# The Newton step of the inverse norms, on GpSimd instead of VectorE

**Profile.** How to read it: one execution, slowest core, us unless ns; L and a number is a source line. 1 busy time by engine, 2 the same in 40 slices (tenths; PEclk the granted TensorE clock), 3 DMA queues, 4 the chain that set the end, 5 groups by cost and what they waited for, 6 DMA issues and landing times.

```text
span 1725.3 us, 60692 instructions
## 1 busy us (share of the span) xinstructions
PE 1473.8 (85%) x23132; PEld 1063.4 (62%) x23132; DVE 1343.9 (78%) x3798; ACT 1366.6 (79%) x4375; POOL 1183.8 (69%) x1238
## 2 busy tenths in 40 slices
PE   4687889898989989889998988998998989898773
PEld 3364666666666666666666666666666666665552
DVE  4667878788888878798887888888787888877552
ACT  3366788887979888797988889798988879788671
POOL 2365767678686767877676787867677786768363
PEclk8699999999999999999999999999999999999996
DMA  3001011021111112110111112011111211111201
GB/s 118 23 15 29 21 27 42 21 57 27 41 27 27 48 33 51 27 48 21 26 48 36 48 27 50 22 31 41 36 48 27 57 27 35 23 30 44 48 17 37
DMA packets 93247, 62.97 MB, mean 36 GB/s; under 512 B 42868, under 2 KB 77856, under 8 KB 92960
## 3 DMA queue, kind: packets, MB, share of 16 engines
q1 hardware_dynamic: 92960, 59.09, 14.1%
HBM read 12.92 MB, written 8.39 MB: 12 GB/s over the span
## 4 chain that ended last, share of the span: by engine, by line
PE 38%; DVE 22%; ACT 19%; issue 11%; POOL 8%; DMA 1%; SPq 1%; POOLq 0%; ACTq 0%; DVEq 0%
ACT probs L977 7%; PE bank L731 6%; PE bank L840 3%; DVE s_low L1213 3%; PE bank L796 3%; PE bank L698 3%; PE bank L745 3%; PE bank L765 3%; DVE qk_sum L1171 2%; DVE qk_tmp L1201 2%; DVE qk_rows L1197 2%; PE bank L807 2%; POOL probs L1405 2%; DVE qk_step L1182 2%; PE bank L677 2%
## 5 line engine op out<-in xcount | busy, mean ns | idle before, releaser
L1392 POOL TENSOR_TENSOR qk_rows<-qk_rows,qk_tmp 128x512 f32<-128x512 f32 x256 | 325.7, 1272 | 113.6 <-DVE qk_tmp L1201 113.5
L977 ACT ACTIVATE probs<-bank,s_low 128x128 f32<-128x128 f32 x1024 | 360.7, 390 | 13.6 <-DVE s_low L1213 13.2
L1405 POOL TENSOR_TENSOR probs<-probs,s_rden 128x512 f32<-128x512 f32 x256 | 261.3, 1042 | 138.3 <-DVE s_rden L1222 138.0
L1395 POOL TENSOR_TENSOR qk_rows<-qk_rows,qk_rnorm 128x512 f32<-128x512 f32 x256 | 268.7, 1050 | 100.8 <-DVE qk_rnorm L1186 90.7
L731 PE MATMUL bank<-wqkv_sb,h_cols 128*128 128x512 f16 x1152 | 275.7, 386 | 22.4 <-ACT probs L977 10.6
L977 ACT ACTIVATION_READ_ACCUMULATOR probs<-bank,s_low 128x1 f32 x1024 | 235.7, 230 | 0.0
L863 ACT ACTIVATE qk_cols<-bank 128x512 f32<-128x512 f32 x256 | 138.9, 596 | 82.7 <-PE bank L745 81.1
L731 PEld LDWEIGHTS bank<-wqkv_sb,h_cols 128*128 128x128 f16 x1152 | 105.3, 99 | 157.4 <-issue 32.8
L1213 DVE TENSOR_REDUCE s_low<-bank 128x4 f32<-128x512 f32 x256 | 164.1, 683 | 37.3 <-PE bank L765 37.2
L1171 DVE TENSOR_REDUCE qk_sum<-qk_rows 128x16 f32<-128x1024 f32 x128 | 155.3, 1213 | 35.5 <-ACT qk_rows L935 34.5
L1201 DVE TENSOR_TENSOR qk_tmp<-bank,rope 128x512 f32<-128x512 f32 x256 | 174.5, 681 | 1.1 <-POOL qk_rows L1392 1.1
(11 more groups left out here) (154 smaller groups left out, 3381.4 us busy)
## 6 DMA issues: line engine op xcount, KB each, us to landing
v_even<-v_rows SPq DMA_DIRECT2D x224, 128.0 KB, 2.3
x_in<-in_L_attn_x SPq DMA_DIRECT2D x16, 256.0 KB, 3.0
kept_rows<-x_in SPq DMA_DIRECT2D x16, 256.0 KB, 3.2
h_rows<-x_att SPq DMA_DIRECT2D x32, 128.0 KB
x_back<-kept_rows SPq DMA_DIRECT2D x16, 256.0 KB, 3.2
out<-x_back SPq DMA_DIRECT2D x16, 256.0 KB, 2.7
h_rows<-x_att SPq DMA_DIRECT2D x32, 112.0 KB
hidden<-in_L_ffn_wqkv SPq DMA_DIRECT2D x1, 768.0 KB
```

The costliest lines, as they stand in the source:

```text
L977: act.activation(probs[st.l][:, a, n, :], bank[b[half]][:, c * P:(c + 1) * P], ACT.Exp, bias=s_low[st.l][:, a, n:n + 1], accum_out=s_sum[s ...
L1392: pool.tensor_tensor(rows(w), rows(w), qk_tmp[l][:, w, :], ALU.add).then_inc(pool_qk.of(st), 1)
L1395: pool.tensor_tensor(heads64(rows(w)), heads64(rows(w)), qk_rnorm[l][:, a, w * HEADS:(w + 1) * HEADS].unsqueeze(2).to_broadcast([P, HEADS, ...
L1405: pool.tensor_tensor(probs[l][:, a, mine, :], probs[l][:, a, mine, :], s_rden[l][:, a, mine].unsqueeze(2).to_broadcast([P, PAIRS, P]), ALU ...
```

**Timings so far.**

| | before |
|---|---|
| time, median of 3 runs | 1726.62 us (1726.5 to 1730.4) |
| profiled execution: time, span | 1727.47 us, 1725.3 us |
| TensorE busy (share of the span) | 1473.8 us (85%) |
| VectorE busy | 1343.9 us (78%) |
| ScalarE busy | 1366.6 us (79%) |
| GpSimd busy | 1183.8 us (69%) |
| mean granted TensorE clock, share of full | 0.968 |
| chain that ended last | PE 38%, DVE 22%, ACT 19%, issue 11%, POOL 8% |
| ScalarE's copies of the transposed q and k waited for TensorE | 81.1 us, 77 times |
| VectorE's Newton step waited for ScalarE's guess | 0.6 us, once |

**Computes.**

```python
def l2norm(t):
    return t / jnp.clip(jnp.linalg.norm(t, axis=-1, keepdims=True), 1e-12)
...
q = l2norm(q) * qs
k = l2norm(k) * ksc
q, k = rotary_xpos(q, k)
o = local_attention(q, k, v)
```

**Patch.** The Newton step leaves VectorE's list. GpSimd makes it inside its own step for the tile, behind the addition of the two products for k and ahead of the scaling of k, in four operations (GpSimd has the multiply by -0.5 and the addition of 1.5 as an operation of their own). The waits of the square sums and of the guess for the buffers of two tiles earlier now name GpSimd's signal. The order of all other steps is as it was.

```diff
-        "norms": [[133197, 143058, 147499, 175379], [285964, 294347, 303987, 311425]],
...
-        dve_rnorm = signal("dve_rnorm", DEPTH, NT, 3)
+        pool_rn = signal("pool_rn", DEPTH, NT, 4)
...
-                    act.wait_ge(*dve_rnorm.at(st, back=2))
+                    act.wait_ge(*pool_rn.at(st, back=2))
...
-                    dve.wait_ge(*dve_rnorm.at(st, back=2))
+                    dve.wait_ge(*pool_rn.at(st, back=2))
...
-                def norms(st, b):
-
-                    l, a = st.l, st.j % 2
-                    y, t, r = qk_guess[l][:, a, :], qk_step[l][:, a, :], qk_rnorm[l][:, a, :]
-                    dve.wait_ge(*act_guess.at(st))
-                    dve.tensor_tensor(t, y, y, ALU.mult).then_inc(dve_rnorm.of(st), 1)
-                    dve.wait_ge(*dve_rnorm.at(st, 1))
-                    dve.scalar_tensor_tensor(out=t, in0=t, scalar=-0.5, in1=qk_ss[l][:, a, :], op0=ALU.mult,
-                                             op1=ALU.mult).then_inc(dve_rnorm.of(st), 1)
-                    dve.wait_ge(*dve_rnorm.at(st, 2))
-                    dve.wait_ge(*pool_qk.at(st, back=2))
-                    dve.scalar_tensor_tensor(out=r, in0=t, scalar=1.5, in1=y, op0=ALU.add,
-                                             op1=ALU.mult).then_inc(dve_rnorm.of(st), 1)
...
+                def newton(st):
+
+                    l, a = st.l, st.j % 2
+                    y, t, r = qk_guess[l][:, a, :], qk_step[l][:, a, :], qk_rnorm[l][:, a, :]
+                    pool.wait_ge(*act_guess.at(st))
+                    pool.tensor_tensor(t, y, y, ALU.mult).then_inc(pool_rn.of(st), 1)
+                    pool.wait_ge(*pool_rn.at(st, 1))
+                    pool.tensor_tensor(t, t, qk_ss[l][:, a, :], ALU.mult).then_inc(pool_rn.of(st), 1)
+                    pool.wait_ge(*pool_rn.at(st, 2))
+                    pool.tensor_scalar(t, t, -0.5, 1.5, ALU.mult, ALU.add).then_inc(pool_rn.of(st), 1)
+                    pool.wait_ge(*pool_rn.at(st, 3))
+                    pool.tensor_tensor(r, t, y, ALU.mult).then_inc(pool_rn.of(st), 1)
...
                         pool.tensor_tensor(rows(w), rows(w), qk_tmp[l][:, w, :], ALU.add).then_inc(pool_qk.of(st), 1)
+                        if n == 0:
+                            newton(st)
                         pool.wait_ge(*pool_qk.at(st, 1 + 2 * n))
-                        pool.wait_ge(*dve_rnorm.at(st))
+                        pool.wait_ge(*pool_rn.at(st))
                         pool.tensor_tensor(heads64(rows(w)), heads64(rows(w)),
```

More of the change, by code:

```diff
@@ L1262, in _ @@
                         "den": (divide_linear, "at"), "mask": (mask_linear, "as"), "h": (lower_h, "h"),
-                        "ss": (sums, None), "norms": (norms, None), "rope": (rotate, "qkv"), "max": (maxima, "s"),
+                        "ss": (sums, None), "rope": (rotate, "qkv"), "max": (maxima, "s"),
                         "rden": (inverse_sums, None), "wo": (add_attention, "wo"),
```

**Forecast.** A chain passing between in-order queues, no single full engine, sets the time: 3.2 us off, 1.8 to 2.4 on, net 0.8 to 1.4 a period, 13 to 24 us over 16 or 17 periods; predicted 1714 us, range 1688 to 1742.

**Effect.** Slower: a run takes 1.9% more time than it did.

| | before | after |
|---|---|---|
| time, median of 3 runs | 1726.62 us (1726.5 to 1730.4) | 1761.21 us (1755.82 to 1761.9) |
| profiled execution: time, span | 1727.47 us, 1725.3 us | 1761.9 us, 1759.8 us |
| VectorE busy | 1343.9 us | 1243.7 us |
| GpSimd busy | 1183.8 us | 1289.4 us |
| mean granted TensorE clock | 0.968 | 0.951 |

The changed kernel takes 1.019 times as long, with a 95% interval of 1.0156 to 1.0224: about 35 us slower.

The account below looks back on a forecast made before the run.

Parts of the forecast that it names:

- 3.2 us of every 99 us period: VectorE's three small operations a tile: removing them takes 0.97 + 1.00 + 1.20 = 3.2 us off the chain of waits each period.
- four operations take GpSimd 1.3 us a tile: GpSimd's list, each tile: four added operations on 128x16, estimated at 1.3 us a tile with about 0.12 us between two.
- GpSimd's busy share was to rise from 69% to near 79%: GpSimd over the whole span: the added operations raise its busy share from 69% to near 79%.
- VectorE's wait of 0.7 us a tile goes: GpSimd's wait for the norms from VectorE, 0.7 us each, goes; a key tile leaves GpSimd about 0.6 us later.
- the delay meets the chain at two places in a period: GpSimd's scaling, begun some 0.9 us later at two chain places a period: 1.8 us and some tenths, 1.8 to 2.4 us.
- the guess is ready in time: ScalarE's guess, for which VectorE waited 0.6 us in all, adds no wait at the step's new place on GpSimd.
- The rival: GpSimd's later tiles delay transposes ScalarE awaits, half by 0.6 us; VectorE's saving becomes idleness: about 1750 us; slower: 0.27.

**Why the prediction was wrong.**

The main cause: the step holds GpSimd's in-order list for longer when GpSimd makes it itself. Between the addition and the scaling of k, GpSimd used to wait for VectorE's result; now four operations stand there. From the start of the one to the start of the other it went from 1.98 to 2.53 us a tile on average, 71 us over the 128 tiles, and about half of that reached the end: 1726.6 to 1761.2 us. With those four operations repeated on GpSimd while VectorE still made the real step, the kernel took 1757.6 us; with no step on any engine it took 1688.7 us. ScalarE's wait for the transposed rows of q and k, which GpSimd's scaling feeds through TensorE, went the same way: 53.5 us with no step, 81.1 before, 104.2 with both and 110.7 us with the change.

The prediction was 1714 us with a range of 1688 to 1742 us; the time came out above the range and on the other side. Point by point:

- That VectorE's step goes, and that 3.2 us of every 99 us period go with it from the chain of waits. This is the step that failed. The operations were on the chain, but the time saved there was not a gain of its own. Once GpSimd's operations were in place, taking VectorE's away brought nothing (1757.6 with both, 1761.2 us with GpSimd's alone). VectorE's step was worth 37.4 us, 2.2 to 2.3 us a period, only where GpSimd didn't have to make it either; that this saving comes with the earlier start of the scaling is read from the traces and wasn't tested apart. The profile before already showed how little one link was worth: two of the three pieces, 1.00 us from 998.27 and 1.20 us from 999.30, led to a scaling on GpSimd that had waited only 0.39 us for them, because GpSimd's own addition ran until 1000.46. Without any step this scaling began 1.36 us after the start of the addition, with the step on VectorE it was 1.65 us: a gain of 0.3 us at this scaling for 2.2 us on the chain. The 3.2 us were also only the three longest pieces; all pieces of the step on the chain between 955 and 1054 us add up to 4.5 us.
- That four operations take GpSimd 1.3 us a tile. Right: 1.24 us in one tile (917.84 to 919.08 us), 0.20 to 0.24 us each. GpSimd's busy share was to rise from 69% to near 79%, and rose to 73% only: that sum counted the gaps between the operations as work, and the four are busy for 0.88 us a tile.
- That VectorE's wait of 0.7 us a tile goes, so that a key tile leaves GpSimd about 0.6 us later. Right: 2.53 - 1.98 = 0.55 us.
- That the delay meets the chain at two places in a period, 1.8 to 2.4 us. The size is that of the net loss: the period grew by 2.2 us (GpSimd's output step began at 912.17 and at 1013.54 us, 101.37 us apart, where the kernel before repeats every 99.2 us). Here, as I read it, lies the error: a delay against the kernel before already has VectorE's part of the path taken out, and I set the 3.2 us against it once more. The places were more than two: between 880 and 981 us the chain of the changed kernel runs through GpSimd's step in five tiles. The second to fourth tile of layer 1 stand in GpSimd's list with almost no idle time between them and cost 0.74 us each when they alone had GpSimd's step; the other five, in part behind waits that absorb the delay, cost 0.49 us each.
- That the guess is ready in time. Right: GpSimd waited for it for 0.8 us in all.
- The rival, with 27% for slower: GpSimd delays the transposes for which ScalarE waits, VectorE's saving becomes idleness, and the kernel takes about 1750 us. This is the path that the time took in the main, though the loss was 35 us and not 24. ScalarE's wait for the transposed rows rose from 81.1 to 110.7 us, and VectorE's busy time fell by 100 us while the kernel took 35 us longer.

VectorE's small operations had long waits in them: one at 999.30 us took 1.19 us where 0.17 is undisturbed, and ended 0.03 us behind GpSimd's addition. By the Trainium skill, page "SBUF — State Buffer", section "SBUF: two separate sides", a VectorE operation with two SBUF inputs and a GpSimd operation that reads SBUF exclude each other for the whole instruction; the rows agree, here and in the other 59 of the step's 384 operations on VectorE that took over 0.3 us more than the shortest of their line: each ended 0.03 us behind a GpSimd operation. The change takes such operations off VectorE, but one that stays now met GpSimd's work: the last operation of the linear attention's feature map went from 409 to 570 ns on average, as 15 of its 64 instances overlapped a GpSimd operation of 1.04 us and ended 0.28 us behind it, and none had before. That is 10 us of VectorE's time; what it did to the kernel's time no run shows.

How much of the loss went by way of TensorE's clock is open. The granted clock fell from 0.968 to 0.951: leaving out the first and the last 60 us, 133 us were spent at the half level against 61 us before (46.5 us without any step). TensorE's busy time rose by 34.8 us with the same matrix multiplications. The 72 us more at the half level can have cost 36 us at most, if TensorE had been what everything waited for; it carried 30% of the chain. An attempt to keep the clock up with filler multiplications at two of TensorE's waits took the changed kernel to 1762.2 us with 109 us still at the half level, and the kernel before to 1741.6 us, so it doesn't separate the two. Three things speak against the clock as a cause of its own, without settling its share. The kernel before took 37.4 us more than the one without any step with only 15 us more at the half level, which can have cost 7.5 us at most. With GpSimd's step in five of eight tiles and none in the others, 100 us were spent at the half level and the kernel took 1727.7 us, as long as the kernel before. And of the 14 times that the clock fell between 300 and 1560 us in the changed kernel, TensorE had waited for GpSimd within the 5 us ahead of 11.

**What to carry to other kernels.**

A wait of an in-order engine for another engine's small result isn't free time that can be filled with making that result: what counted here is how long the list stands between the operation in front and the one behind, 0.63 us with the wait and 1.18 us with the work, on top of the 1.36 us without either. An operation on the chain can be worth far less than its length: here 2.2 us of them ended a wait of 0.39 us. A saving on the chain and a delay against the kernel before must not both be taken from the same interval; ask what the chain would be if the relieved engine cost nothing, and whether the engine that takes the work over has idle time directly behind the new place. GpSimd's busy share of the span (69%) doesn't tell that: the tiles with almost no idle time between them paid half as much again as the others (0.74 and 0.49 us a tile).

**What was not expected of the hardware.**

Two-input GpSimd operations on 128x16 take hardly longer than on 128x4: 221 to 236 ns here, 203 to 249 ns in the kernel before. What makes the step slow there is the number of dependent operations, each with about 0.1 us to the next.

The granted clock went from 1.00 to 0.50 (2.4 to 1.2 GHz) for some 3.4 us, at times 6.8 us, and in the changed kernel in most sequences, in the kernel before in three between 300 and 1560 us. When it fell at 924.5 us in the changed kernel, TensorE had had 1.65 us of idle time, 16 multiplications and 0.3 us of the next 0.60 us of idle time. The length of such idle times alone doesn't decide it. In the kernel before the same place had 1.49 us and 0.60 us of idle time in two neighbouring sequences; the clock stayed at 1.00 behind 906.14 us, and fell behind 806.34 us (a row of TensorE's timeline, then two windows as above; 0.76 is the mean clock over the half us in which it fell):

```profile
806.34 0.69 PE L677 MATMUL bank<-room,la_qk_cols 32*64 32x256 f32 x16 [1.49 <-POOL room L1374]
```

```profile
807.50:808.00 0.50, 0.36 (x8) 0.40 (x10) 0.50 (x3) 0.00 (x0) 0.50 (x2) 0.76 0.00 0
808.00:809.00 1.00, 1.00 (x15) 0.88 (x13) 1.00 (x3) 0.27 (x1) 1.00 (x2) 0.50 0.00 0
```
